# Layer 1 of a CIN tower: DVE's product of slot 7 moved ahead of slot 6's product

## The edit

The last two groups of layer 1 change places: slot 7's product is now DVE's group 4, slot 6's is group 5. DVE issues slot 7's product directly behind slot 3's low part; the wait for that low part stands behind it, ahead of slot 6's product. ScalarE names the groups by their new numbers, so its order of roundings is as it was (slots 4 and 5, slot 6, and slot 7 in the next step). GpSimd's and TensorE's orders are as they were.

```diff
-GROUPS = [("exact", [0]), ("pool", [1, 2]), ("vec", [3]), ("pool", [4, 5]), ("vec", [6]), ("pool", [7])]
+GROUPS = [("exact", [0]), ("pool", [1, 2]), ("vec", [3]), ("pool", [4, 5]), ("pool", [7]), ("vec", [6])]
...
                 if mt >= 1:
-                    high(t - 1, mt - 1, 5)
+                    high(t - 1, mt - 1, 4)
...
                     high(t, mt, 3)
-                    high(t, mt, 4)
+                    high(t, mt, 5)
 
             steps(act, body)
-            high(TILES - 1, TILES - 1, 5)
+            high(TILES - 1, TILES - 1, 4)
...
                 mult1(t, mt, 3)
                 low(t, 0)
+                mult1(t, mt, 4)
                 dve.wait_ge(lo_vec_done, NV * t + 1)
-                mult1(t, mt, 4)
                 mult1(t, mt, 5)
```

## The computation

```python
def _cin_layer(h, x0, W, b):
    z = jnp.einsum('bhd,bmd->bhmd', h, x0).reshape(bsz, H * M, d)
    out = jnp.einsum('bcd,oc->bod', z, W) + b[None, :, None]
    return jax.nn.relu(out)

out0 = _cin_layer(e, e, W0, b0)                    # 32 x 32 products -> 128 rows
next_hidden, direct0 = out0[:, :64, :], out0[:, 64:, :]
direct1 = _cin_layer(next_hidden, e, W1, b1)       # 64 x 32 products -> 128 rows
z = jnp.sum(jnp.concatenate([direct0, direct1], axis=1), axis=-1)
h = jnp.maximum(jnp.concatenate([z, dense_ctx], axis=1) @ W_top1 + b_top1, 0.0)
h = jnp.maximum(h @ W_top2 + b_top2, 0.0)
y = h @ W_top3
```

## Baseline

| | before |
|---|---|
| median of 3 runs | 1028.39 us (1028.32 to 1028.56) |
| profiled execution | 1027.85 us, span 1026.0 us |
| TensorE (PE) busy | 994.4 us, 97% |
| VectorE (DVE) busy | 964.9 us, 94% |
| ScalarE (ACT) busy | 938.6 us, 91% |
| GpSimd (POOL) busy | 894.6 us, 87% |
| granted TensorE clock, mean | 0.987 |
| waits of DVE, 100 to 980 us | 1.4 us, once |
| waits of GpSimd for ScalarE's high parts, 100 to 980 us | 40.9 us, 63 times |
| waits of ScalarE for DVE's zv (slot 0), 100 to 980 us | 15.3 us, 27 times |

### Its profile

How to read it: one execution, slowest core, us unless ns; L and a number is a source line. 1 busy time by engine, 2 the same in 40 slices (tenths; PEclk the granted TensorE clock), 3 DMA queues, 4 the chain that set the end, 5 groups by cost and what they waited for, 6 DMA issues and landing times. The chain is left out here.

```text
span 1026.0 us, 17110 instructions
## 1 busy us (share of the span) xinstructions
PE 994.4 (97%) x3646; PEld 686.1 (67%) x3646; DVE 964.9 (94%) x788; ACT 938.6 (91%) x2675; POOL 894.6 (87%) x514
## 2 busy tenths in 40 slices
PE   3699999999999999999999999999999999999999
PEld 2266676676677677667667766766776676676674
DVE  4699999999999999999999999999999999999990
ACT  2689999999999999999999999999999999999993
POOL 5189999999999999999999999999999999997882
PEclk8699999999999999999999999999999999999999
DMA  7988798888889888888988888888788898888630
GB/s 220 351 320 258 289 323 312 285 280 276 284 290 324 304 274 294 266 282 304 324 291 274 296 263 290 309 316 294 275 293 267 286 321 306 278 287 277 203 79 1
DMA packets 101715, 283.96 MB, mean 277 GB/s; under 512 B 16497, under 2 KB 33649, under 8 KB 85186
## 3 DMA queue, kind: packets, MB, share of 16 engines
q1 hardware_dynamic: 96642, 279.53, 79.3%
q0 software_dynamic: 4096, 4.20, 1.5%
q10 hardware_dynamic: 960, 0.03, 0.1%
HBM read 241.77 MB, written 8.39 MB: 244 GB/s over the span
## 5 line engine op out<-in xcount | busy, mean ns | idle before, releaser
L334 POOL TENSOR_TENSOR z_lo<-z,z_hi 128x1024 fp32r<-128x1024 f32 x320 | 761.9, 2406 | 74.5 <-ACT z_hi L416 68.4
L646 PE MATMUL out<-z_hi,w_hi 128*128 128x512 f32 x960 | 395.4, 412 | 3.1 <-ACT junk L404 1.6
L646 PE MATMUL out<-z_hi,w_lo 128*128 128x512 f32 x960 | 379.7, 395 | 0.0
L646 PE MATMUL out<-z_lo,w_hi 128*128 128x512 f32 x960 | 379.6, 395 | 0.0
L545 DVE TENSOR_TENSOR z<-s,f 128x2048 f32<-128x2048 f32 (+1 forms) x192 | 369.8, 1926 | 1.0
L416 ACT ACTIVATE z_hi<-z 128x2048 fp32r<-128x2048 f32 (+1 forms) x192 | 312.0, 1640 | 3.5 <-DVE z L545 1.9
L634 PE MATMUL out<-z,w0x 128*128 128x512 f32 x512 | 238.5, 610 | 16.7 <-DVE z L558 6.9
L646 PEld LDWEIGHTS out<-z_hi,w_hi 128*128 128x128 f32 x960 | 180.6, 188 | 66.4 <-issue 15.1
L646 PEld LDWEIGHTS out<-z_hi,w_lo 128*128 128x128 f32 x960 | 180.7, 188 | 48.0 <-issue 7.7
L646 PEld LDWEIGHTS out<-z_lo,w_hi 128*128 128x128 f32 x960 | 180.5, 188 | 43.4
L545 DVE TENSOR_TENSOR zv<-s,f 128x1024 f32<-128x1024 f32 x160 | 196.6, 1229 | 5.7
(11 more groups left out here) (69 smaller groups left out, 427.7 us busy)
## 6 DMA issues: line engine op xcount, KB each, us to landing
s<-x_dram SPq DMA_DIRECT2D x128, 1024.0 KB, 8.0
s<-x_dram SPq DMA_DIRECT2D x128, 512.0 KB, 5.6
hid<-hid SPq DMA_DIRECT2D x128, 256.0 KB, 6.3
x<-x_dram SPq DMA_DIRECT2D x64, 256.0 KB, 3.3
x_dram<-emb SPq DMA_DIRECT2D x64, 128.0 KB, 3.2
x4p<-x_dram SPq DMA_DIRECT2D x128, 64.0 KB, 2.3
z4p<-x_dram SPq DMA_DIRECT2D x128, 64.0 KB, 2.3
emb<-in_tables,idx_now POOLq DMA_INDIRECT x120, 6.4
```

The lines of the kernel that those rows point to most:

```text
L334: nc.gpsimd.tensor_tensor(z1_lo[:, s, :, :], z1[:, k, :, :], z1_hi[:, s, :, :].bitcast(F32), ALU.subtract).then_inc(lo_pool_done, 1)
L646: last = nc.tensor.matmul(out1[:, model % 2, :], w[:, j, h, :], z[:, j, h, :], start=(j == 0 and h == 0 and n == 0), stop=(stop and h == 1 ...
```

## Measured

The kernel needs nearly the same time, 0.27% less.

| | before | after |
|---|---|---|
| median, in the same sessions | 1028.4 us, 22 runs | 1025.7 us, 22 runs |
| lowest to highest | 1027.32 to 1031.4 us | 1024.69 to 1028.5 us |
| ratio, 95% interval | | 0.9973 (0.9967 to 0.9979) |
| profiled execution, span | 1027.85 us, 1026.0 us | 1025.39 us, 1023.5 us |
| TensorE, DVE, ScalarE, GpSimd busy | 994.4, 964.9, 938.6, 894.6 us | 991.4, 961.5, 938.6, 894.8 us |

A forecast was written before the change was run, and what follows sets the result against it. The prediction took DVE to set the pace before (30.12 us per pair) and TensorE after (about 30.05). Of DVE's 0.22 us per pair only 0.07 counts: 31 x 0.07 = 2.2, so 1028.4 - 2.2 = 1026.2 us, range 1023.8 to 1028.6.

The forecast's parts named there:

- DVE saves 0.11 us per tile: Slot 7's product between slot 3's low part and slot 6's product covers the dependence: 1.25 us becomes 1.14.
- the 0.22 forecast: DVE's predicted saving per pair of tiles, 0.11 us per tile, 7 us over 64 tiles.
- DVE set the pace before: DVE paces ScalarE, ScalarE paces GpSimd's low part of slot 7, and that sets TensorE's wait; 30.12 us per pair.
- TensorE takes over after about 0.07 us a pair: With the wait for slot 7 gone, TensorE's own 30.05 us or so per pair sets the pace, against 30.12.
- 0.07 x 31 = 2.2 us: Predicted total gain: TensorE's loss of about 0.07 us per pair, over 31 pairs, taken from 1028.4 us.
- Slot 6's later product: Slot 6's product ends about 1.03 us later, at about 504.56 us; ScalarE took it up at 504.88, so nothing waits.
- The forecast way to a slower kernel: ScalarE's rounding of slot 6 waits in some tiles: 0.1 us a pair, 1031.5 us; slower by over 0.2% had chance 0.09.
- the theory: DVE sets the pace before the change, TensorE after it; a matmul less then was to give 4.6 us.

## Review

### Why the prediction was right

**DVE saves 0.11 us per tile.** Slot 3's low part and the product that followed in the same buffer were 1.25 us apart; with slot 7's independent product between them every interval is 1.13 or 1.14. Where nothing held DVE back its period fell from 30.11 to 29.85 us (the pairs that end at 89 and 119 us), 0.26 instead of the 0.22 forecast. The difference did not matter, as so little of the saving counted. The Trainium skill (VectorE: DVE Perf Modes, The DRAIN you can't avoid) says of eight copies in a row that a semaphore after each costs nothing extra over one at the end. For a wait on the operation just ahead this trace does not agree: it is worth 0.11 us here. The trace does agree with the same section's remark that an operation that is not held starts earlier: the independent products start 1.14 us after the one ahead, 0.08 us before its record of 1.22 us ends.

**DVE set the pace before, although TensorE showed as busier.** Cutting 0.27 us a pair from another DVE instruction of the kernel before, with order and gap as they were, gave the same period as the change (30.04 us) and 1026.7 us (ratio 0.9979, and 0.9973 for the change); cutting 0.23 us of matmul from TensorE gave nothing (1028.51 us beside 1028.41). With slot 7's product still ahead of slot 6's, but DVE's wait for slot 3's low part put back right behind that low part, the gap was 1.34 to 1.35 us and the kernel took 1033.3 us. The Trainium skill (Perfetto Trace Analysis, Identifying the Most-Contended Engine) warns that the busy share of the matmuls is no good measure of how close TensorE is to its roofline, as they are pipelined. That 97% against DVE's 94% decides nothing, the traces show: the shares are the same 97% and 94% after the change, where TensorE does set the pace.

**TensorE takes over after about 0.07 us a pair.** This is the main cause of the size of the result: DVE, which set the pace with 30.12 us a pair, got 0.26 us shorter, and only about 0.07 of it reached the end, since TensorE's own need is 30.04 to 30.06 us a pair. The same cut of 0.27 us on DVE, on top of the change, brought nothing (1025.39 us beside 1025.7), and DVE waited for TensorE 28 times, 7.0 us, instead. The Trainium skill (Perfetto Trace Analysis, Optimization Strategy) advises to find the gaps on the most contended engine and what ends them. Here the gap on TensorE was 0.07 us and led by way of GpSimd and ScalarE back to DVE.

**The sum was 0.07 x 31 = 2.2 us; measured were 2.7.** The term that was mis-sized is the 0.07 us for every pair. It is right for the steady part and too small for the first two pairs. There TensorE still had more than 0.07 us to spare (its matmuls stood idle for GpSimd for 0.7 us between 75 and 105 us in both kernels), and the saving counted whole: DVE's period was shorter than before by 0.26 and 0.25 us, then by 0.03 and 0.06. So 0.51 us from two pairs and 1.88 us from the other 28, 0.067 each, are the 2.39 us that the trace shows between the first and the last pair. The other 0.3 us of the medians are not explained by the change; they are less than the 1.3 us by which the start moves from kernel to kernel.

**Slot 6's later product costs nothing.** The prediction left 0.3 us of room between the end of slot 6's product, which moved back by about 1 us, and ScalarE's rounding of it. It was enough. In the changed kernel the product ended at 501.78 + 1.22 = 503.00 us, and ScalarE came to it 0.30 us later, straight from its rounding of slots 4 and 5:

```profile
501.49 1.95 ACT L416 ACTIVATE z_hi<-z 128x2048 fp32r<-128x2048 f32 x1
503.30 1.07 ACT L418 ACTIVATE z_hi<-zv 128x1024 fp32r<-128x1024 f32 x1
```

No wait of this rounding for DVE stands in the list from 100 to 980 us. The forecast way to a slower kernel did not come about.

**What the theory lacked** is seen only beyond the change. With a matmul of 0.23 us less per pair in the changed kernel, 4.6 us were expected and 1.4 came (1024.3 us). The trace of that kernel shows a ring of waits through DVE, ScalarE, GpSimd, TensorE and back to DVE that takes 59.99 us for two pairs, 30.0 a pair, only 0.05 below TensorE's need. That the ring is what stopped the fall is a reading of the trace; no run shortened the ring there. By this reading three limits stand within 0.2 us of each other after the change: TensorE 30.05, the ring 30.0, DVE alone 29.86.

### What to carry to other kernels

When several engines are over 90% busy, compare the period that each needs for itself, not their busy shares: the saving on the slowest counts only down to the next. A cheap place to find it is an instruction that waits for the one right ahead of it on its own engine; put an independent one between. To learn which engine sets the pace, cut a little from one engine at a time, in the kernel before and after; a cut that comes back as a wait of the same size, with the period unchanged, shows that it was not that one.

### What the runs showed of the hardware

A DVE product that waits for DVE's own instruction just ahead starts 0.11 us later than one that doesn't (1.25 us against 1.14, 128x1024). The wait costs time also where the product writes another buffer than the one that the instruction ahead reads. In that case, with the wait moved to slot 7's product, which also waits for a semaphore of GpSimd, the gap was 1.34 to 1.35 us; what the extra 0.10 us are is open, as the wait for GpSimd by itself cost nothing (1.13 to 1.14 us before and after the change). So moving a wait by one instruction, from behind slot 7's product to ahead of it, cost 0.25 us a pair (30.29 against 30.04) and 7.6 us of the kernel's time (1033.3 against 1025.7).

DVE's wait for TensorE of about 0.18 us stood in no list of waits as long as it was short: it showed only as two products of 2.54 us where 2.35 are usual. Made longer by a further cut on DVE, it was listed: 7.0 us, 28 times.
